# Second product of the experts in q, k and v: one fp32 product against three fp32r products of split operands

## What was changed

`xvs` becomes an fp32r tile; VectorE also writes the remainder `xvs_low`, per sample, from the same PSUM bank, which is released only then. U of q, k and v is split once (high part by ScalarE, low part by GpSimd), and each product with U becomes three fp32r products. The new tiles lie in memory that the embedding used before; the output bias gets a tile and a load of its own, and the splits of the output matrices on GpSimd move one iteration ahead.

```diff
@@ QK and V on TensorE
                         if cc == 0:
                             xvs_ready.wait(pe, g, tensor)
-                        products.append((u_w[name][:, cols], xvs[tensor][:]))
+                            if g == NG:
+                                pe.wait_ge(u_lower, tensor + 1)
+                        products += [(u, x) for x, u in split_operands(f"uT_{name}", (slice(None), cols), xvs[tensor][:],
+                                                                       xvs_low[tensor][:])]
...
                         if mix:
-                            products.append((xvs[2][:, cols], u_w["v"][:]))
+                            products += split_operands("uT_v", slice(None), xvs[2][:, cols], xvs_low[2][:, cols])
@@ XV on VectorE
                     if n == 0:
                         cT_ready.wait(dve, g, 3)
+                    ps = ring("XV", g, n, 0)
                     nc.vector.tensor_tensor(
                         xvs[n][:].rearrange("p (b t) -> p b t", b=G),
-                        ring("XV", g, n, 0)[:, 0:GT].rearrange("p (b t) -> p b t", b=G),
+                        ps[:, 0:GT].rearrange("p (b t) -> p b t", b=G),
                         cT[:, n, span(g)].unsqueeze(2).broadcast_to([128, G, T]), ALU.mult
-                    ).then_inc(xvs_ready.sem, 1)
+                    ).then_inc(xvs_high_ready.sem, 1)
+                    xvs_high_ready.wait(dve, g, n)
+                    for s in range(G):
+                        cols, b = slice(s * T, (s + 1) * T), sample(g, s)
+                        ins = nc.vector.scalar_tensor_tensor(
+                            xvs_low[n][:, cols], ps[:, cols], cT[:, n, b:b + 1], xvs[n][:, cols].bitcast(F32),
+                            ALU.mult, ALU.subtract)
+                    ins.then_inc(xvs_ready.sem, 1)
@@ once, on ScalarE and GpSimd
+                def split_u():
+                    for n in "qk":
+                        nc.scalar.activation(upper["uT_" + n][:], plain["uT_" + n][:], ACT.Copy).then_inc(u_upper, 1)
...
+                def rest_u(n, name):
+                    pool.wait_ge(u_upper, n + 1)
+                    nc.gpsimd.tensor_tensor(lower[name][:], plain[name][:], upper[name][:].bitcast(F32), ALU.subtract
+                                            ).then_inc(u_lower, 1)
...
-                    {-4: first_constants, 0: later_constants, 3: rests_mT, 4: rests_vT, 7: rests_o})
+                    {-4: first_constants, 0: later_constants, 3: rests_mT, 4: rests_vT, 5: rests_u, 6: rests_o})
@@ loads
-                for t, a in [(u_w[n], A["uT_" + n]) for n in PROJ] + [(gw1T, A["gw1T"]), (gw2T, A["gw2T"]),
+                for t, a in [(u_w[n], A["uT_" + n]) for n in PROJ] + [(out_bias, A["rows"][len(ROWS) - 1].partition_broadcast(128)), (gw1T, A["gw1T"]), (gw2T, A["gw2T"]),
```

More of the change, by code:

```diff
@@ L50 @@
 NCOLS = 22
-MIXES, RESTS = 9, 7
+MIXES, RESTS = 9, 8
 ROWS = ("bproj", "g2", "b2", "ob")
@@ L276, in network @@
         cols = sb("cols", [128, NCOLS])
-        rows = sb("rows", [128, len(ROWS), D])
+        with ExitStack() as first:
+            rows = first.enter_context(nc.sbuf_tensor("rows", [128, len(ROWS) - 1, D], F32))
+        xvs_low = [sb("xvs_low2", [128, GT], F32R)]
+        upper["uT_k"] = sb("uT_k_upper", [ER, D], F32R)
+        sb("rows_rest", [128, (len(ROWS) - 2) * D - GT])
+        out_bias = sb("out_bias", [128, D])
         bias_qs = sb("bias_qs", [128, KC])
         two = sb("two", [128, PCH, 2])
[L281 to L284, removed]
+        with ExitStack() as first:
+            wsum, ybias, yt, *z = (first.enter_context(nc.sbuf_tensor(n, [128, D], F32))
+                                   for n in ("wsum", "ybias", "yt", "z0", "z1"))
+        xvs_low = [sb(f"xvs_low{n}", [128, GT], F32R) for n in range(2)] + xvs_low
+        upper["uT_q"] = sb("uT_q_upper", [ER, D], F32R)
+        sb("passes_rest", [128, 4 * D - 2 * GT])
         pstat = sb("pstat", [128, BLOCKS, 2, 6])
@@ L334, in network @@
         half = [[], [sb(f"k_half{p}", [128, KC, 2, GT]) for p in range(2)]]
-        xvs = [sb(f"xvs{n}", [128, GT]) for n in range(3)]
+        xvs = [sb(f"xvs{n}", [128, GT], F32R) for n in range(3)]
         mwide = [sb(f"mwide{p}", [128, SLOTS, T], F32R) for p in range(2)] + mwide_later
@@ L379, in network @@
         last_out_filled, last_res_ready = (Event(sem(n), G, first=LAST) for n in ("last_out_filled", "last_res_ready"))
+        u_upper, u_lower = sem("u_upper"), sem("u_lower")
         o_upper, o_lower, rows_clear = sem("o_upper"), sem("o_lower"), sem("rows_clear")
@@ L403, in network @@
         xv_filled, xvs_ready = mixture_event("xv_filled", 3), mixture_event("xvs_ready", 3)
+        xvs_high_ready = mixture_event("xvs_high_ready", 3)
         ov_filled, xvo_high_ready = mixture_event("ov_filled"), mixture_event("xvo_high_ready")
@@ L528, in V @@
                         xvs_ready.wait(pe, g, 2)
+                        if g == NG:
+                            pe.wait_ge(u_lower, 3)
                     for i in range(2):
@@ L842, in split_o @@
                 def split_o():
+                    nc.scalar.activation(upper["uT_v"][:], plain["uT_v"][:], ACT.Copy).then_inc(u_upper, 1)
                     for n in ("mT_o", "vT_o", "uT_o"):
@@ L858, in _ @@
                 run("act", dict(XT=XT, QK=QK, V=V, SX=SX, G=G_, AV=AV, TC=TC, LNX=LNX, TE=TE, ET=ET, EX=EX),
-                    {-4: split_linear, 2: split_mT, 3: split_vT, 6: split_o})
+                    {-4: split_linear, 2: split_mT, 3: split_vT, 5: split_u, 6: split_o})
             @block.vector
@@ L1199, in HB @@
                     xn_ready.wait(pool, g, G - 1)
-                    nc.gpsimd.tensor_tensor(hg, hg, row("ob")[0:T].unsqueeze(1).broadcast_to([T, G, D]), ALU.add
+                    if g == NG:
+                        pool.wait_ge(rest_loaded, 16 * RESTS)
+                    nc.gpsimd.tensor_tensor(hg, hg, out_bias[0:T].unsqueeze(1).broadcast_to([T, G, D]), ALU.add
                                             ).then_inc(hob_ready.sem, 1)
@@ L1253, in rests_vT, with rests_u @@
                         weight_rest(6 + n, "vT_" + w)
+                def rest_u(n, name):
+                    pool.wait_ge(u_upper, n + 1)
+                    nc.gpsimd.tensor_tensor(lower[name][:], plain[name][:], upper[name][:].bitcast(F32), ALU.subtract
+                                            ).then_inc(u_lower, 1)
+                def rests_u():
+                    for n, w in enumerate("qk"):
+                        rest_u(n, "uT_" + w)
                 def rests_o():
+                    rest_u(2, "uT_v")
                     for n, name in enumerate(("mT_o", "vT_o", "uT_o")):
@@ L1297, in _ @@
                 load_block(0)
-                sp.dma_start(rows[:], A["rows"].partition_broadcast(128)).then_inc(rows_loaded, 16)
+                sp.dma_start(rows[:], A["rows"][0:len(ROWS) - 1].partition_broadcast(128)).then_inc(rows_loaded, 16)
                 load_block(1)
@@ L1358, in program @@
         for n in "qkv":
-            k["plain"][f"lw_{n}"], k["lower"][f"lw_{n}"] = place_in_turn(f"lw_{n}", [128, KC, D])
-            k["uT"][n] = place(f"uT_{n}", [ER, D])
+            if n == "q":
+                with nc.sbuf_tensor("lw_q", [128, KC, D], F32) as k["plain"]["lw_q"]:
+                    pass
+                with nc.sbuf_tensor("lw_q_lower", [128, KC, D], F32R) as k["lower"]["lw_q"]:
+                    pass
+                k["upper"]["uT_v"] = place("uT_v_upper", [ER, D], F32R)
+                place("lw_q_rest", [128, D])
+            else:
+                k["plain"][f"lw_{n}"], k["lower"][f"lw_{n}"] = place_in_turn(f"lw_{n}", [128, KC, D])
+            k["uT"][n], k["lower"][f"uT_{n}"] = place_in_turn(f"uT_{n}", [ER, D])
+            k["plain"][f"uT_{n}"] = k["uT"][n]
         k["uT"]["o"], k["lower"]["uT_o"] = place_in_turn("uT_o", [ER, D])
```

## The program it belongs to

```python
def _svd_moe(x, Wm, U, S, V, b, idx, gates):
    main = jnp.einsum('bsd,od->bso', x, Wm)
    Ug, Sg, Vg = (U[idx], S[idx], V[idx])
    xv = jnp.einsum('bsd,bkrd->bksr', x, Vg)
    xvs = xv * Sg[:, :, None, :]
    eo = jnp.einsum('bksr,bkor->bkso', xvs, Ug)
    expert = jnp.einsum('bkso,bk->bso', eo, gates)
    return main + expert + b

q = _svd_moe(hidden, qWm, qU, qS, qV, qb, top_idx, gates) * SCALE
k = _svd_moe(hidden, kWm, kU, kS, kV, kb, top_idx, gates)
v = _svd_moe(hidden, vWm, vU, vS, vV, vb, top_idx, gates)
attn = softmax(einsum('bhsd,bhtd->bhst', q, k))
ctx = einsum('bhst,bhtd->bhsd', attn, v)
out = _svd_moe(ctx, oWm, oU, oS, oV, ob, top_idx, gates)
```

## Where the time went without the edit

| | before |
|---|---|
| time, median of 3 runs | 624.86 us (624.51 to 628.1) |
| profiled execution: time / span | 625.79 us / 623.8 us |
| TensorE matmul busy | 568.5 us (91%) |
| TensorE weight load busy | 445.4 us (71%) |
| VectorE busy | 417.5 us (67%) |
| ScalarE busy | 259.2 us (42%) |
| GpSimd busy | 242.2 us (39%) |
| chain that ended last | PE 81%, DVE 12%, ACT 3%, DMA 2% |

### Its profile

The page is one execution under the profiler, slowest core; times in us unless marked ns, Lnnn a source line. Parts: engine busy times, 40 slices in busy tenths (PEclk is TensorE's granted clock), DMA queues, the critical chain, the costliest instruction groups (busy, mean ns, idle before and its releaser), DMA issues.

```text
span 623.8 us, 14586 instructions
## 1 busy us (share of the span) xinstructions
PE 568.5 (91%) x6010; PEld 445.4 (71%) x6010; DVE 417.5 (67%) x1041; ACT 259.2 (42%) x513; POOL 242.2 (39%) x280
## 2 busy tenths in 40 slices
PE   5747998999899999999999999999999999999786
PEld 2525776787687787777767678787787787877566
DVE  5663886888589778755666657667576576573754
ACT  2223452543445354242454443544435435424242
POOL 4626345341327144234455333543543335416000
PEclk9767999999799999999999999999999999999999
DMA  8740220100000000000000000001001010010001
GB/s 298 220 156 7 69 69 3 68 9 3 1 9 10 3 2 1 1 2 2 2 1 3 2 1 31 2 1 32 2 2 31 1 32 2 1 31 2 8 27 60
DMA packets 10606, 18.82 MB, mean 30 GB/s; under 512 B 1902, under 2 KB 7966, under 8 KB 10541
## 3 DMA queue, kind: packets, MB, share of 16 engines
q1 hardware_dynamic: 9869, 17.84, 8.9%
q0 software_dynamic: 672, 0.05, 0.2%
HBM read 12.94 MB, written 3.74 MB: 27 GB/s over the span
## 4 chain that ended last, share of the span: by engine, by line
PE 81%; DVE 12%; ACT 3%; DMA 2%; issue 1%; SPq 0%; POOL 0%; ACTq 0%; DVEq 0%
PE psA L490 37%; PE psS L545 14%; PE psO L623 9%; PE psO L490 8%; PE psN L634 4%; DVE mtop L901 3%; PE psN L644 2%; PE psS L563 2%; DVE probs L893 2%; PE psA L499 2%; DMA hid<-z 1%; PE psA L579 1%; ACT q_full L755 1%; PE psA L724 1%; DMA cols<-in_cols 1%
## 5 line engine op out<-in xcount | busy, mean ns | idle before, releaser
L1167 POOL TENSOR_SCALAR q_half<-q_full,parity 128x456 f32<-128x456 f32 x64 | 91.1, 1435 | 111.6 <-ACT q_full L755 90.2
L893 DVE TENSOR_TENSOR probs<-psS,mask 114x912 f32<-114x912 f32 x64 | 67.8, 1100 | 22.0 <-PE psS L545 21.9
L901 DVE TENSOR_REDUCE mtop<-psS 114x8 f32<-114x912 f32 x64 | 67.9, 1103 | 9.8 <-PE psS L545 9.7
L775 ACT ACTIVATE probs<-psS 114x912 f32<-114x912 f32 x64 | 56.1, 929 | 21.1 <-PE psS L545 21.1
L545 PE MATMUL psS<-q_half,k_full 32*114 32x228 f32 x1024 | 64.4, 366 | 0.0
L623 PE MATMUL psO<-probs,v_ext 114*32 114x114 f32 x2048 | 64.0, 266 | 0.0
L1167 POOL TENSOR_SCALAR k_half<-k_full,parity 128x456 f32<-128x456 f32 x32 | 45.2, 1423 | 41.3 <-ACT k_full L755 41.3
L623 PEld LDWEIGHTS psO<-probs,v_ext 114*32 114x32 f32 x2048 | 48.1, 111 | 13.2 <-issue 7.8
L789 ACT ACTIVATE avT<-psO 128x456 f32<-128x456 f32 x64 | 35.2, 550 | 51.0 <-PE psO L623 50.9
L1159 POOL TENSOR_TENSOR rstd<-ve,nhalf 114x4 f32<-114x4 f32 x16 | 16.5, 1032 | 93.3 <-DVE mneg L880 83.0
L545 PEld LDWEIGHTS psS<-q_half,k_full 32*114 32x114 f32 x1024 | 46.1, 174 | 6.8 <-issue 5.6
(11 more groups left out here) (251 smaller groups left out, 1400.9 us busy)
## 6 DMA issues: line engine op xcount, KB each, us to landing
xin<-in_xin SPq DMA_DIRECT2D x9, 896.0 KB, 6.2
out<-hid SPq DMA_DIRECT2D x7, 308.0 KB
hid<-z SPq DMA_DIRECT2D x9, 128.0 KB, 2.6
out<-hid SPq DMA_DIRECT2D x7, 144.0 KB
wraw<-in_w_proj SPq DMA_DIRECT2D x2, 384.0 KB, 3.6
rows<-in_rows SPq DMA_DIRECT2D x1, 512.0 KB, 7.4
gath<-in_coeff,idx POOLq DMA_INDIRECT x20, 2.6
out<-hid SPq DMA_DIRECT2D x4, 77.0 KB
```

Source lines behind the costliest of these rows:

```text
L775: nc.scalar.activation(of_pair(probs[s % 2], p), pair(p), ACT.Exp).then_inc(probs_ready.of(g).sem, 1)
L893: nc.vector.tensor_tensor(of_pair(probs[s % 2], p), pair(p), mask[:].unsqueeze(1).unsqueeze(1).broadcast_to([T, 2, SLOTS, T]), ALU.mult).t ...
L901: nc.vector.tensor_reduce(mtop[s][:, 2 * p:2 * p + 2], pair(p), AX.X, ALU.max).then_inc(max_done.sem, 1)
L1167: ins = nc.gpsimd.tensor_scalar(half[tensor][g % 2][:, cc, par], full[tensor][g % 2][:, cc], parity[:, par:par + 1], None, ALU.mult)
```

## Forecast, written ahead of the run

The prediction took TensorE as nearly saturated in the eight mixture groups, so its savings and its waits for VectorE both reach the end. It summed 624.9 + 19 lost - 7 saved = 637 us, range 627 to 643.

## Measured

New time over old: 1.0421, so slower.

The kernel with the change takes 651.97 us (median of 4 runs, 651.38 to 652.05), against 624.72 us for the one before (4 runs, 624.51 to 628.1): 4.2% slower, ratio 1.0421, 95% interval 1.0385 to 1.0457. The profiled execution took 651.92 us, its span is 649.9 us, 26.1 us longer than before.

A forecast was written before the change was run, and what follows sets the result against it.

The forecast's parts named there:

- Three fp32r products in place of one fp32 product save about 0.9 us per group: TensorE's products with U in the eight mixture groups: about 0.9 us saved per group, 7 us over eight groups.
- Twelve remainders are 3.3 us per group, 27 us in all: VectorE's added work between the first scaling and mwide: four remainders for each of three tensors, 1.07 us per four.
- 2.5 to 3 us are lost per iteration: TensorE's scores start later behind mwide, with nothing else to issue: 2.5 to 3 us in each of seven iterations.
- 17 to 21 us lost against 7 saved: Whole-kernel sum: VectorE's delay over seven iterations against TensorE's shorter products, 624.9 + 19 - 7 = 637 us.
- the way to the other side: Slack in other iterations absorbs VectorE's delay, TensorE keeps its 7 us: 618 us; faster by over 1% got chance 0.10.
- The splits of U and the extra load are single, early and small: Splitting U and the added load: called single, early and small, with no term of their own in the sum.

## Afterwards

### Why the prediction was right in direction and wrong in size

The prediction was 637 us with a range of 627 to 643; the kernel took 651.97 us. The main cause of the loss is that the new remainders (`xvs_low`) stand in a stretch of VectorE's ordered work that TensorE has to wait for, and that TensorE comes out of most of these waits at half clock. The stretch runs from the scaling of XV(q) to `mwide`, the product that the next scores wait for. Measured over six full mixture iterations (profiled executions): 245.40 us before; 239.87 us with the three fp32r products and no remainders; 256.32 us with the remainders and with products that nobody reads put into TensorE's waits, which keep its clock up; 266.59 us with the change. So -5.5 us for the products, +16.5 us for the waits, +10.3 us for the clock, +21.2 us in all. Outside these six iterations the span grew by another 4.9 us (1.3 us before them, 3.6 us after), which makes the 26.1 us by which the profiled span grew.

- Three fp32r products in place of one fp32 product save about 0.9 us per group: right. Without the remainders an iteration took 0.92 us less. Three products with 456 columns took 0.63 us against 0.77 us.
- Twelve remainders are 3.3 us per group, 27 us in all, in one stretch that ends in mwide, with the scores right behind it: the place was right, the size somewhat high. VectorE's busy time grew by 23.7 us, 3.0 us per group. The stretch grew from 6.68 to 9.45 us, and in the waits of TensorE the remainders and mwide now release 12.5 + 7.1 us, where the scaling had released 1.9 us.
- 2.5 to 3 us are lost per iteration: right for the waits alone. With the waits filled and the clock up, an iteration took 2.74 us more than without the remainders (256.32 - 239.87, over six).
- "17 to 21 us lost against 7 saved" as the whole sum: this step failed. It priced the waits at a steady clock and put what follows them at nothing. In the six iterations the clock fell after five of the six pairs of waits, and the loss was 10.3 us, about 2 us for each fall (1.5 to 2.8). Behind them filling the waits took another 1.5 us off the span (82.23 to 80.71 us). Together this is 11.8 of the missing 15 us; what is left is not taken apart further, but lies in part in group 8, where the clock fell too. The kernel before showed a granted clock of 1.00 all through these iterations, with no wait longer than about 1.1 us in them. But ahead of them, in the linear layer, it has a wait of 3.09 us, and behind that a granted clock of 0.54 from 160 to 165 us, with TensorE busy throughout; that the clock can fall after a wait could have been read there:
```profile
158.46 1.23 PE L713 MATMUL psA<-ident,cparts 128*15 128x128 f32 x5 [3.09 <-DVE cparts L1040]
```
- VectorE's delay is taken up by slack in the other iterations, 618 us (the way to the other side): it was not; all seven iterations wait. But with twelve instructions of the same shape behind mwide (they read `xvs` in place of the bank and wrote no true remainder), in VectorE's idle time before it scales the expert product of the output projection, the six iterations took 239.88 us, and the kernel 622.41 us. The slack exists, only not where the change put the work.
- The splits of U and the extra load are single, early and small: nothing in the traces speaks against it; the kernel without the later remainders has all of them and is 4.0 us faster than before.

On the clock: in one iteration of the change the granted clock was 1.00 during a pause of 2 us, then 0.50 from about 440.5 to 447.3 us; products of 456 columns started 0.38 us apart there and 0.21 us apart after it. The Trainium skill, on the page "TensorE: Matmul & The Clock Gate", section "HAM oscillation — how this bites in real kernels", describes a kernel that waits in every step, loses the full clock in the wait and starts each next step at half rate, and counts the loss as the throttled time times (1 - 1.2/2.4). The trace agrees in the main: by windows of 1 us the six iterations hold 23.9 us at half clock, which makes about 12 us by that rule, and keeping TensorE busy gave back 10.3 us; some of the throttled time lies inside the second waits, where it costs nothing. It differs in that here the clock held through the first wait (in this iteration it fell about 0.9 us after that wait had ended), and did not fall in every iteration.

### What to carry to other kernels

When one engine is saturated and another works in a fixed order beside it, an instruction is priced by the wait that ends behind it: here twelve instructions cost 2.7 us of waiting per iteration in front of mwide, and instructions of the same shape cost nothing behind it (239.88 us for six iterations, against 239.87 without them). A new wait of TensorE has a second price, the half-clock stretch that may follow, here about 2 us for 3 us of waits; look at the granted clock in 1 us windows before calling a wait only as long as it is. To tell the two apart, fill the wait with products that nobody reads and that end before the wait would: what the kernel then gains is the clock's share.

### What the runs showed of the hardware that was not expected

Two waits of 1.9 and 1.0 us, with 0.9 us of products between them, were enough for the clock to fall in a stream that is otherwise nearly always busy; with products that nobody reads in these waits it did not fall. In the kernel before, waits of up to 1.06 us in these iterations were followed by no fall, and neither were five of 1.25 to 1.34 us between 578 and 600 us. It doesn't fall each time: one iteration of the change had the same two waits (1.89 and 1.04 us) and no fall, and took 43.23 us, as much as the 43.14 us with filled waits, where the later iterations with a fall took 44.8 to 45.8 us. Four windows of that iteration and of the next (window, its length, TensorE busy and instructions, granted clock, DMA share, GB/s):
```profile
392.00:396.00 4.00, 2.47 (x12) 1.00 0.17 48
396.00:400.00 4.00, 2.60 (x54) 1.00 0.22 72
...
436.00:440.00 4.00, 2.16 (x18) 1.00 0.32 98
440.00:444.00 4.00, 3.16 (x52) 0.56 0.05 19
```
With the remainders and the one fp32 product with U, it fell in all six iterations. With the change, the half clock lasted 3.4 us in three iterations, where it set in behind the second wait, and 6.8 us in two, where it set in before that wait had ended; against the iterations with filled waits they took 1.5 to 1.7 and 2.6 to 2.8 us more. What decides is left open. And adding products that nobody reads to a nearly saturated TensorE made the kernel 9.5 us faster (642.46 against 651.97 us).
